# Recurrent loop: gate matmuls split 18 and 18, and another order of VectorE's fourth evaluation

### What is the reference?

```python
# GRU, per time step
gi = x @ W_ih + b_ih;  gh = h @ W_hh + b_hh
r, z = sigmoid(i_r + h_r), sigmoid(i_z + h_z)
n = tanh(i_n + r * h_n)
h = (1 - z) * n + z * h
# oscillators, four evaluations per time step
i_couple = tanh(q) @ coupling.T
dq = q - q**3 / 3 - p + drive + i_couple + bias
dp = EPSILON * (q + ALPHA - BETA * p)
# q_next = clip(q + DT/6 (dq1 + 2 dq2 + 2 dq3 + dq4)), p_next likewise
```

### Which lines change?

One constant, one order, one semaphore.

`GRU_CUT` counts the column blocks of the gates (6 matmuls each) that stand behind the fourth coupling: 4 before, so 24 matmuls, and 12 behind the first coupling; now 18 and 18. On VectorE the fourth evaluation's `lin` moves ahead of the third part of tanh, `base` moves ahead of the third part of h, and `lin` waits on a semaphore of its own for `lin_q4`; each of these instructions has one wait. The load of ScalarE's table for sigmoid and tanh moves ahead of the 12 copies that fill `gi`.

```diff
-GRU_CUT = 4
+GRU_CUT = 3
...
+            act.preload_act_table_set("sigmoid_and_others")
             act.wait_ge(prep_ready, 1)
             for m in range(2 * JT):
...
-            act.preload_act_table_set("sigmoid_and_others")
             nc.scalar.copy(gh_ps[:, 4:6, PARTS, :], bhn[:]).then_inc(gi_slot_ready, 1)
...
-            nc.vector.scalar_tensor_tensor(lin_q4[:], qe[3][:], 1.0 / 3.0, q_mix[:], ALU.mult, ALU.add)
+            nc.vector.scalar_tensor_tensor(lin_q4[:], qe[3][:], 1.0 / 3.0, q_mix[:], ALU.mult, ALU.add).then_inc(lin_q4_ready, 1)
             if more2:
                 dve_h_rest(dve, i + 2)
             dve_t_rest(dve, n)
             dve_cub(dve, n, qe[3])
+            dve.wait_ge(lin_q4_ready, i + 1)
+            dve_lin(dve, STEP[3], pv[3], lin_q4).then_inc(lin_ready, 1)
             dve_t_part3(dve, n)
-            dve_lin(dve, STEP[3], pv[3], lin_q4).then_inc(lin_ready, 1)
+            dve.wait_ge(lin_ready, i + 1)
+            dve_base(dve, STEP[3])
             dve.wait_ge(p_third_ready, i + 1)
             if more2:
                 dve_h_part3(dve)
-            dve.wait_ge(lin_ready, i + 1)
-            dve_base(dve, STEP[3])
             dve.wait_ge(base_ready, n)
             dve_next_p(dve, STEP[3], p_third, p_raw).then_inc(p_raw_ready, 1)
```

More of the change, by code:

```diff
@@ L227, in build @@
             sem("cub_ready"), sem("base_ready"), sem("couple_ready"))
-        lin_ready, p_ready = sem("lin_ready"), sem("p_ready")
+        lin_ready, p_ready, lin_q4_ready = sem("lin_ready"), sem("p_ready"), sem("lin_q4_ready")
         q_clipped, p_raw_ready = sem("q_clipped"), sem("p_raw_ready")
```

### Where does the old version spend its time?

One profiled execution on the slowest core, in us unless ns is written; L12 is line 12 of the kernel. 1 busy time (PEld: TensorE's weight loads), 2 busy tenths in 40 slices (PEclk: granted clock), 3 DMA queues, 4 the chain that ended last, 5 costly groups with the idle time before them and its releaser, 6 DMA issues.

```text
span 975.0 us, 48752 instructions
## 1 busy us (share of the span) xinstructions
PE 741.2 (76%) x18376; PEld 597.1 (61%) x18376; DVE 799.9 (82%) x5679; ACT 427.7 (44%) x2049; POOL 466.4 (48%) x2213
## 2 busy tenths in 40 slices
PE   4577777877777777777777777777777777777797
PEld 1322323346767677767677777777777777777574
DVE  5667766019999999999999999999999999999466
ACT  2346666344444444444444444444444444444321
POOL 6422222026565656565656565655565656565100
PEclk9779999585555555555555555555555555555799
DMA  8233100000000000000000000000000000000000
GB/s 227 81 100 96 46 4 5 1 1 3 5 4 5 4 4 4 4 4 4 3 5 4 4 4 4 4 5 3 5 4 4 4 4 4 5 4 4 1 17 28
DMA packets 9955, 17.59 MB, mean 18 GB/s; under 512 B 3450, under 2 KB 6328, under 8 KB 9592
## 3 DMA queue, kind: packets, MB, share of 16 engines
q1 hardware_dynamic: 8456, 13.03, 4.8%
q10 hardware_dynamic: 1264, 1.44, 0.4%
HBM read 4.62 MB, written 1.26 MB: 6 GB/s over the span
## 4 chain that ended last, share of the span: by engine, by line
DVE 63%; PE 14%; ACT 13%; issue 6%; SPq 2%; DMA 2%; ACTq 1%; POOL 0%; POOLq 0%; DVEq 0%
DVE tst L666 8%; DVE tst L670 7%; DVE cub L675 6%; DVE base L683 5%; ACT tst L500 5%; DVE u L661 4%; DVE p L686 4%; PE psum L1068 4%; DVE gsum L655 4%; ACT rz L482 3%; PE psum L1131 2%; DVE q L689 2%; DVE p_raw L686 2%; DVE lin_dp L696 2%; ACT pt L571 2%
## 5 line engine op out<-in xcount | busy, mean ns | idle before, releaser
L958 PE MATMUL psum<-tst,cpl_parts 128*128 128x8 bf16 x12288 | 412.6, 169 | 155.7 <-ACT tst L500 155.4
L958 PEld LDWEIGHTS psum<-tst,cpl_parts 128*128 128x128 bf16 x12288 | 371.3, 105 | 188.9 <-ACT tst L500 188.0
L942 PE MATMUL psum<-hst,whh_parts 128*128 128x24 bf16 (+2 forms) x4608 | 159.1, 174 | 7.1 <-DVE hst L651 2.7
L942 PEld LDWEIGHTS psum<-hst,whh_parts 128*128 128x128 bf16 x4608 | 143.6, 104 | 15.2 <-issue 6.0
L500 ACT ACTIVATE tst<-q 128x16 f32<-128x16 f32 x256 | 55.5, 217 | 176.4 <-DVE q L689 176.4
L666 DVE TENSOR_TENSOR tst<-tst 128x16 f32<-128x16 f32 x512 | 94.1, 184 | 29.2 <-ACT tst L500 19.7
L859 DVE TENSOR_REDUCE mx<-psum 128x2 f32<-128x512 f32 x128 | 85.4, 687 | 32.5 <-PE psum L1035 31.2
L670 DVE TENSOR_TENSOR tst<-tst 128x16 f32<-128x16 f32 x512 | 100.2, 196 | 0.0
L683 DVE SCALAR_TENSOR_TENSOR base<-cub,lin 128x16 f32<-128x16 f32 x512 | 86.1, 168 | 0.2
L503 ACT ACTIVATE sq<-q 128x16 f32<-128x16 f32 x384 | 78.6, 205 | 0.0
L360 POOL TENSOR_TENSOR lin_qd<-drive_half,q 128x16 f32<-128x16 f32 x128 | 28.5, 223 | 98.9 <-DVE q L773 98.5
(11 more groups left out here) (175 smaller groups left out, 1531.5 us busy)
## 6 DMA issues: line engine op xcount, KB each, us to landing
qs<-q_parts SPq DMA_DIRECT2D x48, 64.0 KB, 2.0
ks<-k_parts SPq DMA_DIRECT2D x48, 64.0 KB, 2.0
mask<-in_cond ACTq DMA_DIRECT2D x1, 1024.0 KB, 5.3
xn<-in_x SPq DMA_DIRECT2D x1, 1024.0 KB, 7.7
qs<-fill SPq DMA_DIRECT2D x2, 512.0 KB, 8.5
ks<-fill SPq DMA_DIRECT2D x2, 512.0 KB, 11.3
result<-qs SPq DMA_DIRECT2D x8, 128.0 KB, 1.7
whh<-in_L_cond_W_hh SPq DMA_DIRECT2D x1, 768.0 KB
```

Source lines behind the costliest of these rows:

```text
L942: mm = nc.tensor.matmul(gh_ps[:, j, 0:g, :], whh_parts[:, w, k, P * j:P * j + P], h_up[:, 0:g, k, :], start=(w == 0 and k == 0), stop=(w = ...
L958: mm = nc.tensor.matmul(couple_ps[:, o, :], cpl_parts[:, w, k, P * o:P * o + P], t_up[:, g, k, :], start=(g == 0 and w == 0 and k == 0), s ...
```

### How long did it take before?

| what | value |
|---|---|
| time, median of 3 runs (lowest, highest) | 980.11 us (971.41, 983.1) |
| the profiled execution: its time, its span | 976.91 us, 975.0 us |
| busy share of the span: VectorE, TensorE, GpSimd, ScalarE | 82%, 76%, 48%, 44% |
| granted TensorE clock in the loop | 0.5 of full speed, that is 1.2 GHz |
| one step, from tanh to tanh of the fourth evaluation | 599.83 to 605.23 us |
| 24 coupling matmuls of the fourth evaluation | 600.10 us, lasting 0.83 |
| 12 gate loads behind the first evaluation | from 602.20 us |
| tanh of the second evaluation, first coupling load after it | 602.61 us, 602.88 us |

### What happened to the run time?

The kernel now needs 1.1% less time.

| | before | after |
|---|---|---|
| time, median of 12 runs each (lowest, highest) | 977.01 us (971.41, 983.1) | 965.76 us (963.3, 972.4) |
| the profiled execution: time, span | 976.91 us, 975.0 us | 967.39 us, 965.5 us |
| busy VectorE, TensorE, ScalarE, GpSimd | 82%, 76%, 44%, 48% | 83%, 77%, 45%, 49% |

The ratio of after to before is 0.9885, 95% interval 0.9856 to 0.9915: about 11 us, or 1.15%, faster. The 980.11 us in the table ahead of the prediction is the median of the first three of these twelve runs of before.

The account below looks back on a forecast made before the run. A serial chain (VectorE's q write, ScalarE's tanh, 24 coupling matmuls, next q write) was taken to bound the loop; 0.06 to 0.07 us a step, 8 to 9 us, plus about 1 us for the table load, took 980 to 971 us, range 961 to 983.

Parts of the forecast that it names:

- The price of the split in the first evaluation: First evaluation: 18 gate loads end near 601.50, the tanh lets the coupling start at 601.49; 0.05 to 0.07 us gained.
- That the six moved matmuls cost nothing behind the first coupling: Behind the first coupling: the six moved matmuls go into the gap before 602.88, wide enough (602.20 + 0.49).
- That the new order brings q_raw forward by 0.02 us: Fourth evaluation: base issues about 0.1 us earlier, matmuls end at most a few hundredths later, q_raw about 601.00; 0.02 gained.
- The way that it could end slower: Fourth evaluation: tanh's third part, 0.09 us later, delays q_raw; later h part cancels the split's gain; 0.05 us/step more, 986 us.
- the sum: Loop: gains of the fourth and first evaluations together, 0.06 to 0.07 us a step, 8 to 9 us in all.
- The table load: ScalarE's table load, moved earlier: worth about 1 us, once.

### Why was the prediction right, and where one step of it failed?

The kernel went from 977.01 to 965.76 us, a ratio of 0.9885 (0.9856 to 0.9915). A step of the loop has four evaluations; each opens with a tanh on ScalarE, and its coupling is the 24 matmuls that follow from that tanh. The main cause is the split of the gate matmuls, 18 behind the fourth coupling and 18 behind the next step's first, in place of 24 and 12. Before, the weight loads of 24 gate matmuls (gate loads) stood behind the fourth coupling and TensorE was still at them when the first evaluation's tanh was ready, so the first coupling started 0.342 us behind the start of its tanh; with 18 it starts at 0.267, as in the second evaluation. With the split alone the kernel was 0.9931 of before (0.9894 to 0.9969), and the loop of 128 steps shrank from 690.9 to 678.2 us. With the new VectorE order alone (lin ahead of the third part of tanh, base ahead of the third part of h; gates 24 and 12) it was 1.0134 (1.008 to 1.0188) of before, and the loop grew to 700.9 us. The whole change has a loop of 680.7 us.

- **The price of the split in the first evaluation** was forecast at 0.05 to 0.07 us a step, since the loads would end near the point at which the tanh lets the coupling start. Measured: the evaluation went from 1.398 to 1.327 us. That is right, at the upper end, and 0.071 of the 0.081 us a step that were gained.
- **That the six moved matmuls cost nothing behind the first coupling** was right. Even with 24 loads there (gates 12 and 24) the second coupling started at 0.267 us, and the loop took 681.0 us.
- **That the new order brings q_raw forward by 0.02 us** failed, in sign. It was to let VectorE write q_raw earlier, with the matmuls ending at most a few hundredths later. VectorE was indeed ready earlier: p_raw, which q_raw follows by 0.09 with the split alone, moved from 1.060 us behind the fourth tanh to 0.968 in the whole change. But the third part of tanh, which the last four coupling matmuls need, went from 0.560 to 0.645, the matmuls' end from 1.075 to 1.134, and q_raw, which follows that end by 0.037 in the whole change, from 1.153 to 1.171. So the order costs about 0.02 us a step beside the split: 680.7 us of loop for 678.2. This rests on one traced execution of each; another execution with the order, of the kernel with the gates 12 and 24, has 1.171 and 681.0 as well. The whole times, 0.9885 for the whole change and 0.9931 for the split alone, are too wide to settle it and point the other way. VectorE's chain was longer than the matmuls by some 0.04 us only, and the order spent 0.059 of the matmuls' time to shorten it.
- **The way that it could end slower** was named: the third part of tanh, 0.09 us later, ends the coupling and goes whole into q_raw, and the later third part of h takes back what the split gives. Alone, the order does the second and little of the first: the third part of tanh comes 0.082 us later and the matmuls end 0.068 later, but q_raw comes only 0.013 later, since before it was VectorE's chain that held it; the gate loads begin at 1.169 us for 1.086, the first coupling at 0.402 for 0.342, and the first evaluation takes 1.458 us. With 18 gate matmuls the later start fits: the last of the loads begins at 1.595, and 0.027 behind it is 1.622, before the point at which the tanh lets the first coupling start, 1.379 + 0.267 = 1.646. So the order, which lengthened the loop by 10.0 us alone, lengthens it by 2.5 beside the split.
- **A gain that the sum didn't have**: with the split alone the fourth evaluation fell too, from 1.397 to 1.365 us. The second part of h, which VectorE subtracts ahead of that of tanh, comes 0.245 us behind the fourth tanh instead of 0.295, and VectorE's work behind it moves forward with it. That holds in the runs with the split and not with the order alone (0.293). It gave 0.032 us a step, and the order took 0.022 of it back; so the whole fourth evaluation gained 0.010. That q_raw itself came at 1.171 us in the changed kernel for 1.191 before, the 0.02 earlier that were forecast, is luck: the split brought it forward by 0.038 and the order put it back by 0.018. Why the second part of h comes earlier was not isolated.
- **The table load** was put at 1 us, once, without a reason given. From the end of the last copy into gi to the first tanh of the loop passed 5.84 us before, 5.83 with the split alone and 4.88 in the changed kernel: 0.96 us.

The loop was summed at 0.06 to 0.07 us a step, 8 to 9 us. Its two terms, 0.02 in the fourth evaluation and 0.05 to 0.07 in the first, make 0.07 to 0.09, 9 to 11.5 us; the smaller sum fits the first coupling's start alone, from 601.56 to between 601.49 and 601.50. The traces show 10.2 us for the loop and 0.96 for the table. The forecast of 971 us counted from 980, the median of three runs, where twelve have 977.01; it forecast a gain of 9 us, and 11 were measured.

### What carries over to other kernels?

Work that fills an engine's gap should be measured against the moment when the critical work is ready for that engine, not against the gap's mean: here 18 matmuls fitted, 24 made the first coupling wait 0.075 us a step, and 12 behind the fourth coupling gained nothing over 18. Before moving an instruction ahead on a nearly full engine, ask which one it pushes back and who waits for that; one slot of 0.09 us on VectorE moved the end of the coupling by 0.06. A change with two parts that comes out faster can hold one that is slower by itself, as the order was here (1.0134 of before): try each alone.

### What did the runs show of the hardware that was not expected?

**Where a VectorE and a GpSimd subtraction overlap, the later one takes longer.** In the second evaluation VectorE's subtraction for tanh and GpSimd's subtraction for p run at the same time. First the timeline of the kernel before, then of the changed one:

```profile
602.84 0.22 POOL L370 TENSOR_TENSOR p_diff<-p 128x16 f32<-128x16 f32 x1
602.86 0.22 DVE L666 TENSOR_TENSOR tst<-tst 128x16 f32<-128x16 f32 x1
```

```profile
607.37 0.17 DVE L666 TENSOR_TENSOR tst<-tst 128x16 f32<-128x16 f32 x1
607.38 0.26 POOL L370 TENSOR_TENSOR p_diff<-p 128x16 f32<-128x16 f32 x1
```

Over the 126 steps VectorE's subtraction took 0.224 us on average in the kernel before, where GpSimd began first in 122 of them, and 0.179 in the changed kernel, where VectorE began first in 120; GpSimd's took 0.223 and 0.252. The later one is longer by 0.03 to 0.045 us. The few steps of each kernel with the other sequence agree: VectorE's took 0.176 us in the 4 of before and 0.223 in the 6 of the changed kernel. The Trainium skill, page "SBUF — State Buffer", section "Who interferes with whom", says that a VectorE instruction with two SBUF inputs contends with a GpSimd instruction that reads SBUF, and calls the port pair that the two engines share an exclusive lock. The trace agrees that the later one is slowed; it is lengthened by 0.03 to 0.045 us, not by the 0.18 to 0.22 that the record of the first one lasts. With the split the VectorE instructions that follow in that evaluation come earlier (the third part of tanh at 0.46 us behind the tanh for 0.54, the gates' sum at 0.73 for 0.755), and the GRU's chain with them. That this is why the second part of h (line 647) comes sooner in the fourth evaluation is read from the traces; no run isolated it.

**The table load took 1.28 us, and moving it gave back 0.96.** It has the same length both times (211.45 us before, where the next ScalarE instruction began at 212.74; 186.22 after, in a gap). The Trainium skill, page "ScalarE activation tables: per-element evaluation and per-set limits", section "What a function is on this engine", gives 1283 ns for a load between sets, and the trace agrees.

**The stretch ahead of the loop varies.** The first tanh of the loop came between 212.1 and 220.5 us in the five profiled executions, though the kernels hardly differ there, and the median of the kernel before was 977.01 us in one comparison and 971.27 in the other. Behind the loop's last tanh 66.8 to 70.4 us followed. The scatter goes with TensorE's granted clock outside the loop, which mixes the two levels, 1.2 and 2.4 GHz: over the first 205 us its mean, as a share of 2.4, was 0.85 in the execution with 220.5, 0.88 in those with 217.3 and 216.9, and 0.93 and 0.91 in those with 213.7 and 212.1, while from 230 to 850 us it was 0.50, 1.2 GHz, in all five. Whole runs agree: of the changed kernel's twelve the fastest, 963.3 us, had a mean clock of 0.623 and the slowest, 972.4, one of 0.607. Parts worth 2 us are told apart by the loop in the traces, not by whole times.
